# Two recurrent layers on one core: the norm's mean from split float32r parts, a stacked tail in the second product, and new written orders

**Profile.** The page is one execution under the profiler, slowest core; times in us unless marked ns, Lnnn a source line. Parts: engine busy times, 40 slices in busy tenths (PEclk is TensorE's granted clock), DMA queues, the critical chain, the costliest instruction groups (busy, mean ns, idle before and its releaser), DMA issues. The chain is left out here.

```text
span 4502.2 us, 90636 instructions
## 1 busy us (share of the span) xinstructions
PE 4329.1 (96%) x31384; PEld 2927.0 (65%) x31384; DVE 3480.2 (77%) x8566; ACT 3273.4 (73%) x7769; POOL 1363.7 (30%) x1829
## 2 busy tenths in 40 slices
PE   8899999999999998799999999999999999999988
PEld 7644444444444443577777777777777777777767
DVE  7699889999988984577777777777777777777745
ACT  2268778777777777587878787776877878787853
POOL 3212222222222222333333333333333333333303
PEclk9889999999999999799999999999999999999989
DMA  8823443333433331100000000010100000000007
GB/s 289 287 42 64 76 97 75 69 55 58 81 71 65 70 62 48 52 25 20 25 20 25 15 20 24 20 52 15 69 25 20 25 20 25 17 27 16 20 18 294
DMA packets 177900, 269.93 MB, mean 60 GB/s; under 512 B 79024, under 2 KB 105264, under 8 KB 176688
## 3 DMA queue, kind: packets, MB, share of 16 engines
q1 hardware_dynamic: 173344, 260.27, 21.3%
q10 hardware_dynamic: 4112, 4.00, 0.4%
HBM read 158.25 MB, written 105.38 MB: 59 GB/s over the span
## 5 line engine op out<-in xcount | busy, mean ns | idle before, releaser
L731 ACT ACTIVATE a_pt<-a_ring 128x512 f32<-128x512 f32 (+3 forms) x2560 | 1168.6, 546 | 335.1 <-PE a_ring L848 325.4
L781 DVE TENSOR_REDUCE a_mx<-a_ring 128x1 f32<-128x512 f32 (+2 forms) x1904 | 1156.8, 667 | 86.5 <-PE a_ring L862 62.7
L1145 POOL TENSOR_TENSOR l_rn<-l_ssm,l_half 128x8 f32<-128x8 f32 x256 | 431.0, 1684 | 1133.7 <-DVE l_ssm L1403 1133.7
L862 PE MATMUL a_ring<-s_ks,s_qs 48*128 48x512 f32 (+3 forms) x2560 | 618.4, 430 | 27.8 <-PEq L136 17.2
L886 PE MATMUL a_ot<-a_pt,a_vt 128*32 128x512 f32 (+3 forms) x5120 | 608.4, 550 | 2.1 <-POOL a_pt L671 1.0
L848 PE MATMUL a_ring<-s_qs,s_ks 49*128 49x512 f32 (+3 forms) x2560 | 605.0, 440 | 1.7 <-DVE a_mx L781 0.2
L1234 ACT ACTIVATE l_pr<-l_pr,l_negm 128x256 f32<-128x256 f32 (+1 forms) x1024 | 505.3, 503 | 2.8 <-DVE l_negm L1455 2.4
L862 PEld LDWEIGHTS a_ring<-s_ks,s_qs 48*128 48x128 f32 x2560 | 299.1, 192 | 308.8 <-DVE a_mx L781 137.0
L848 PEld LDWEIGHTS a_ring<-s_qs,s_ks 49*128 49x128 f32 x2560 | 282.1, 188 | 319.8 <-DVE a_mx L781 111.9
L1250 ACT ACTIVATE l_pr<-l_pr,l_rden 128x256 f32<-128x256 f32 (+1 forms) x1024 | 456.4, 505 | 24.7 <-DVE l_rden L1463 21.8
L1152 POOL TENSOR_TENSOR l_work<-l_work,e_rot 128x512 f32<-128x512 f32 x256 | 345.7, 1350 | 306.5 <-DVE l_work L1411 306.5
(11 more groups left out here) (167 smaller groups left out, 8913.5 us busy)
## 6 DMA issues: line engine op xcount, KB each, us to landing
qk_d<-p_parts SPq DMA_DIRECT2D x16, 2048.0 KB, 10.0
s_qs<-qk_d SPq DMA_DIRECT2D x180, 128.0 KB, 6.8
s_ks<-qk_d SPq DMA_DIRECT2D x180, 128.0 KB, 9.6
e_rot<-rot_s SPq DMA_DIRECT2D x32, 512.0 KB, 3.9
x_d<-l_dx SPq DMA_DIRECT2D x32, 512.0 KB, 2.7
e_xt<-x_d SPq DMA_DIRECT2D x24, 513.0 KB, 4.9
p_x_in<-x SPq DMA_DIRECT2D x16, 512.0 KB, 8.8
x_d<-p_xt SPq DMA_DIRECT2D x16, 512.0 KB, 4.9
```

What stands on the lines that cost most here:

```text
L731: act.activation(pt[:, (g * STEPS + s) % NPT, 2 * piece + f, q0:CHUNK], bank("step", g, k, f)[:, q0:CHUNK], ACT.Exp).then_inc(exp_done.sem, 1)
L781: dve.tensor_reduce(mx[:, pr, f:f + 1, t, kc], ring[:, banks[f], 0:w], AX.X, ALU.max)\
L862: mm = pe.matmul(bank("unit", G, n, f)[:, 0:w], qs[rows, v, pr, q0:q0 + P], ks[rows, v, pr, kc * CHUNK:kc * CHUNK + w], start=True, stop=k ...
L1145: pool.tensor_tensor(out=rn[:, a * HEADS:(a + 1) * HEADS], in0=ssm[:, a * HEADS:(a + 1) * HEADS], in1=half[:, 0:HEADS], op=ALU.pow).then_i ...
```

**Old kernel.**

- median of 3 runs: 4491.24 us (4490.78 to 4496.64)
- span of the profiled execution: 4502.2 us
- TensorE busy (PE): 4329.1 us, 96%
- VectorE busy (DVE): 3480.2 us, 77%
- ScalarE busy (ACT): 3273.4 us, 73%
- GpSimd busy (POOL): 1363.7 us, 30%
- first and last product of the layers: about 1803 and 4394 us after the start

**Computes.**

```python
xn = _layernorm(x)
s = attention(xn)                 # 16 heads of 16, causal, whole sequence, projections in and out
g = _silu(ffn(xn))                # DEPTH = 2 layers, below
return x + s * g

def _layer(x, wqkv, qs, ksc, wo, lg, lb, w1, b1, w2, b2):
    h = shift_token(x)            # second half of the columns comes from the token before
    q, k, v = jnp.split(h @ wqkv, 3, axis=-1)      # 8 heads of 64
    q, k = rotary_xpos(l2norm(q) * qs, l2norm(k) * ksc)
    o = local_attention(q, k, v)  # window 128, each tile looks at itself and the one before
    x = x + o @ wo
    h = shift_token(x)
    mu = h.mean(-1, keepdims=True)
    var = h.var(-1, keepdims=True)
    h = (h - mu) / jnp.sqrt(var + 1e-05) * lg + lb
    h = h @ w1 + b1
    a, g = jnp.split(h, 2, axis=-1)                # 682 columns each: five blocks of 128 and a tail of 42
    h = a * jax.nn.gelu(g, approximate=False)
    return x + h @ w2 + b2
```

**Patch.** The mean is made from float32r parts: ScalarE rounds x1 into `n_hi`, GpSimd subtracts that from x1 into `n_lo`, and four float32r products with a full 128x128 matrix of 1/256 replace the two float32 products. The high part of the tail of u lies in the lower rows of `u_tail` and its low part in the upper rows; the tail rows of w2 are put in both places, so that two products make what three made. The lists of TensorE, VectorE, ScalarE and GpSimd are written anew; SyncE's is as it was.

```diff
+        mean_sq = sb("mean_sq", [P, P], F32R)
+        u_tail = sb("u_tail", [P, CHUNK], F32R)
...
+            pool.memset(u_tail[:, :].bitcast(F32), 0.0).then_inc(init, 1)
+            pool.memset(mean_sq[:, :].bitcast(F32), 1.0 / DIM).then_inc(init, 1)
...
+            def low_x1(B, l, b, n, more):          # GpSimd
+                c, k = divmod(n, KT)
+                wait(pool, "x1_hi_ready", B, n + 1)
+                pool.tensor_tensor(out=n_lo[:, k], in0=x1[:, k, 1 - k:1 - k + CHUNK], in1=n_hi[:, k].bitcast(F32),
+                                   op=ALU.subtract).then_inc(S["x1_lo_ready"].sem, 1)
...
             def around(do, c):                     # GpSimd, new; elsewhere in it norms and cosines alternate in pairs
+                do("norms", 8 * c + 6)
+                do("low_x1", 2 * c - 2)
+                do("low_x1", 2 * c - 1)
+                do("norms", 8 * c + 7)
+                do("cosines", 8 * c + 6)
+                do("cosines", 8 * c + 7)
+                do("load", 2 * c + 2)
+                do("root", c - 1)
...
+            def high_x1(B, l, b, n, more):         # ScalarE
+                c, k = divmod(n, KT)
+                if k == 0:
+                    wait(act, "g_done", B, c * MT)
+                    wait(act, "a_done", B, c * (MT - 1))
+                wait(act, "x1_ready", B, n + 1)
+                act.activation(n_hi[:, k], x1[:, k, 1 - k:1 - k + CHUNK], ACT.Copy)\
+                   .then_inc(S["x1_hi_ready"].sem, 1)
...
             def high_u(B, l, b, k, more):          # ScalarE
-                act.activation(u_hi[rows, k % 2], gl[rows, k % 2], ACT.Copy).then_inc(S["u_hi_ready"].sem, 1)
+                high = u_tail[rows, :] if k % MT == MT - 1 else u_hi[rows, k % 2]
+                act.activation(high, gl[rows, k % 2], ACT.Copy).then_inc(S["u_hi_ready"].sem, 1)
...
             def low_u(B, l, b, k, more):           # VectorE
+                if k % MT == MT - 1:
+                    high, low_ = u_tail[rows, :], u_tail[gate_rows(k % MT)[0], :]
+                else:
+                    high, low_ = u_hi[rows, k % 2], u_lo[rows, k % 2]
...
             def mean(B, l, b, c, more):            # TensorE
-                wait(pe, "x1_ready", B, (c + 1) * KT)
-                products(net, [(mean_col[:, :].broadcast_to([P, P]), x1[:, 0, 1:]),
-                               (mean_col[:, :].broadcast_to([P, P]), x1[:, 1, 0:CHUNK])])\
+                wait(pe, "x1_lo_ready", B, (c + 1) * KT)
+                products(net, [(mean_sq[:, :], part[:, k]) for k in range(KT) for part in (n_hi, n_lo)])\
                     .then_inc(S["mean_done"].sem, 1)
...
             def net_out(B, l, b, k, more):         # TensorE
+                    if m == MT - 1:
+                        steps = [(w2_lo[:, m, cols], u_tail[:, :]), (w2_hi[:, m, cols], u_tail[:, :])]
+                    else:
+                        steps = three(w2_hi[:, m, cols], w2_lo[:, m, cols], u_hi[:, k % 2], u_lo[:, k % 2])
...
     w2[:HID] = a["L0_ffn_w2"].transpose(1, 0, 2)
+    w2[(MT - 1) * P + HALF:(MT - 1) * P + HALF + MTAIL] = w2[(MT - 1) * P:HID]
```

More of the change, by code:

```diff
@@ L1121, in _ @@
             pool.memset(mean_col[:, :], 1.0 / DIM).then_inc(init, 1)
-            pool.wait_ge(init, 3)
-            for n in ("h_ready", "rn_ready", "cos_ready", "rstd_ready"):
+            pool.memset(u_tail[:, :].bitcast(F32), 0.0).then_inc(init, 1)
+            pool.memset(mean_sq[:, :].bitcast(F32), 1.0 / DIM).then_inc(init, 1)
+            pool.wait_ge(init, 5)
+            for n in ("h_ready", "rn_ready", "cos_ready", "rstd_ready", "x1_lo_ready"):
                 S[n].open(pool)
@@ L1161, in around @@
             def around(do, c):
[L1162 to L1183, removed]
+                do("load", 2 * c + 1)
+                do("norms", 8 * c)
+                do("norms", 8 * c + 1)
+                do("cosines", 8 * c)
+                do("cosines", 8 * c + 1)
+                do("norms", 8 * c + 2)
+                do("norms", 8 * c + 3)
+                do("cosines", 8 * c + 2)
+                do("cosines", 8 * c + 3)
+                do("norms", 8 * c + 4)
+                do("norms", 8 * c + 5)
+                do("cosines", 8 * c + 4)
+                do("cosines", 8 * c + 5)
+                do("norms", 8 * c + 6)
[6 more added lines that the diff above has]
+                do("root", c - 1)
+            program(pool, dict(load=load, norms=norms, cosines=cosines, root=root, low_x1=low_x1),
+                    dict(low_x1=CPB * KT, load=CPB * KT, norms=2 * TILES, cosines=2 * TILES, root=CPB), around)
         @block.scalar
@@ L1308, in around @@
                 do("high_o", 4 * c - 1)
-                do("exps", 16 * c + 1)
-                do("keep_v", 4 * c + 2)
                 do("square", 8 * c + 6)
                 do("scale_p", 16 * c + 1)
+                do("exps", 16 * c + 2)
+                do("keep_v", 4 * c + 2)
                 do("keep_p", 16 * c)
-                do("exps", 16 * c + 2)
+                do("scale_p", 16 * c + 2)
                 do("high_q", 4 * c + 2)
                 do("keep_p", 16 * c + 1)
+                do("exps", 16 * c + 3)
@@ L1317, in around @@
                 do("square", 8 * c + 7)
-                do("exps", 16 * c + 3)
-                do("scale_p", 16 * c + 2)
+                do("high_x1", 2 * c - 2)
                 do("scale_p", 16 * c + 3)
+                do("high_x1", 2 * c - 1)
+                do("keep_p", 16 * c + 2)
                 do("high_k", 4 * c + 2)
+                do("keep_p", 16 * c + 3)
                 do("exps", 16 * c + 4)
-                do("keep_p", 16 * c + 2)
                 do("exps", 16 * c + 5)
                 do("squares", c - 1)
-                do("keep_p", 16 * c + 3)
+                do("load", c + 1)
@@ L1339, in around @@
-                do("gelu", 6 * c - 6)
+                do("exps", 16 * c + 6)
                 do("high_o", 4 * c)
                 do("high_q", 4 * c + 3)
+                do("exps", 16 * c + 7)
+                do("square", 8 * c + 8)
+                do("gelu", 6 * c - 6)
+                do("keep_p", 16 * c + 5)
+                do("scale_p", 16 * c + 6)
                 do("gelu", 6 * c - 5)
+                do("square", 8 * c + 9)
+                do("scale_p", 16 * c + 7)
+                do("keep_p", 16 * c + 6)
@@ L1360, in around @@
                 do("high_u", 6 * c - 1)
+                do("square", 8 * c + 10)
                 do("exps", 16 * c + 8)
+                do("square", 8 * c + 11)
                 do("exps", 16 * c + 9)
@@ L1375, in around @@
                 do("keep_p", 16 * c + 10)
+                do("square", 8 * c + 13)
                 do("exps", 16 * c + 12)
-                do("square", 8 * c + 13)
-            act.wait_ge(init, 3)
+                do("keep_p", 16 * c + 11)
+                do("exps", 16 * c + 13)
+                do("scale_p", 16 * c + 12)
+                do("keep_v", 4 * c + 5)
+                do("high_o", 4 * c + 2)
+                do("scale_p", 16 * c + 13)
+                do("keep_p", 16 * c + 12)
+                do("high_q", 4 * c + 5)
+                do("exps", 16 * c + 14)
+                do("exps", 16 * c + 15)
+                do("scale_p", 16 * c + 14)
+                do("keep_p", 16 * c + 13)
+                do("scale_p", 16 * c + 15)
+                do("high_k", 4 * c + 5)
+            act.wait_ge(init, 5)
             program(act, dict(
                 load=load, square=square, keep_v=keep_v, high_q=high_q, high_k=high_k, exps=exps, keep_p=keep_p,
-                scale_p=scale_p, high_o=high_o, squares=squares, high=high, gelu=gelu, high_u=high_u),
-                dict(load=CPB, square=2 * TILES, keep_v=TILES, high_q=TILES, high_k=TILES, exps=UNITS,
+                scale_p=scale_p, high_o=high_o, squares=squares, high=high, gelu=gelu, high_u=high_u,
+                high_x1=high_x1),
+                dict(high_x1=CPB * KT, load=CPB, square=2 * TILES, keep_v=TILES, high_q=TILES, high_k=TILES, exps=UNITS,
                      keep_p=UNITS, scale_p=UNITS, high_o=TILES, squares=CPB, high=CPB * KT, gelu=CPB * MT,
@@ L1523, in low_u @@
                 rows = gate_rows(k % MT)[1]
-                dve.tensor_tensor(out=u_lo[rows, k % 2], in0=gl[rows, k % 2], in1=u_hi[rows, k % 2].bitcast(F32),
+                if k % MT == MT - 1:
+                    high, low_ = u_tail[rows, :], u_tail[gate_rows(k % MT)[0], :]
+                else:
+                    high, low_ = u_hi[rows, k % 2], u_lo[rows, k % 2]
+                dve.tensor_tensor(out=low_, in0=gl[rows, k % 2], in1=high.bitcast(F32),
                                   op=ALU.subtract).then_inc(S["u_lo_ready"].sem, 1)
@@ L1534, in around @@
             def around(do, c):
[L1535 to L1559, removed]
@@ L1599, in around @@
-                do("normalise", 8 * c + 4)
-                do("divisors", 16 * c - 3)
-                do("maxima", 16 * c - 2)
```

(144 more changed lines are left out.)

116 lines of the change are left out of this document (22 added, 94 removed).

**Effect.** The kernel now needs 0.97% more time.

The kernel after took 4537.83 us (median; 4534.90 to 4545.91) against 4493.94 us for the kernel before in the same series: the ratio is 1.0097, 95% interval 1.0081 to 1.0113. The profiled execution of after spans 4533.2 us.

The account below looks back on a forecast made before the run. TensorE was taken to bound the stage of the two layers; 4491 us less 42 saved plus 10 given back made about 4459 us. The prediction was 4458 us, range 4440 to 4478 us.

Parts of the forecast that it names:

- its sum: Stage of the two layers: 4491 us less 42 saved plus 10 given back, about 4459 us.
- TensorE bounds the stage, so work taken out comes off the end nearly in full: Stage of the two layers: TensorE busy 496.07 of 500 us, so nearly all work removed from its queue shortens the time.
- The size of the saving: TensorE's mean and stacked tail: 27 us from the mean and 15 us from the tail over 32 chunks, together 42 us.
- The order around the spreading gives back 8 to 16 us: Between variance and spreading of 1/sigma: two weighing units instead of four, 0.5 us less cover, costing 8 to 16 us.
- The longer way to the mean is just covered: Before the mean: ScalarE's rounding and GpSimd's subtraction are just covered by work placed ahead; a few us allowed.
- VectorE, ScalarE and GpSimd have room for what they are given: Steady stretch of the stage: busy 377, 394 and 175 of 500 us, so these engines can take the added work.
- The sentence on the other side: Mean waits behind the norms' powers, late low parts delay queries and keys: 2 us or more a chunk, about 4513 us; 0.06 slower.

**Why the prediction was wrong.**

**The main cause of the 44 us.** The new orders make VectorE's rotations start together with GpSimd's cosine products and its low part of the input. A half rotation with both operands in SBUF then takes up to 1.53 us instead of 0.42; the mean in a 1000 us stretch went from 421 to 609 ns, 102 us over the stage, and the low parts of the keys behind them came late for TensorE, which waited 30.7 us more for them over the stage. With GpSimd's step kept at its length but most of its SBUF traffic left out, the kernel with the new orders took 4493 us instead of 4538, the time of the kernel before. With the cosine products simply cut short it took 4475 us, and the same cut in the old orders, where rotations don't collide, changed nothing (4498 against 4498). The prediction put this at nothing: its sum has no term for what the orders make two engines do at the same time. The Trainium skill, "SBUF — State Buffer", section "Who interferes with whom", says that a VectorE instruction with two SBUF inputs contends with a GpSimd instruction that reads SBUF. The trace agrees: all 130 long rotations overlap such an operation, while 349 of VectorE's maxima, with one operand in PSUM, overlap such operations too and take 419 ns, as the others do. The same page of the Trainium skill, section "SBUF: two separate sides", has the first of the two hold the shared ports for its whole instruction. That fits the 1.3 us products, but not the powers: 128 half rotations of the kernel before run beside a 1.64 us power over 128x8, and none takes over 0.43 us; there the measurement decides.

**"TensorE bounds the stage, so work taken out comes off the end nearly in full."** This step failed too. It was read from 496 busy us of 500. With the old orders kept and only TensorE's 39 us taken away, the kernel took 4496 us against 4498: nothing came off. The busy share hides two things. It mixes two halves of a chunk: in 27 us of network ScalarE was busy 14 us, in 35 us of softmax it was busy 34.2. And matmuls are drawn 0.39 us long at a distance of 0.23, so short waits don't show as idle time. The tail saves right ahead of the softmax half, and the wait for ScalarE's first scaled probabilities took back 21.6 us; the rest went to waits for squares and scores. These probabilities don't hang on TensorE's tail products: ScalarE waited for VectorE's first maxima (1.56 us idle in one chunk, 1.82 with the cheaper arithmetic), loaded a table for 1.28 us and then made the exponentials. That the saving met this wait is measured; that ScalarE paces the whole softmax half is argued from its busy share, as no step was taken from it there.

**The size of the saving.** Right: the mean fell from 1.81 to 1.03 us and the tail step by 0.44 us, 39 us for 42 forecast.

**"The order around the spreading gives back 8 to 16 us."** The cover shrank as forecast, by about 0.5 us a chunk, but the wait came out larger: 0.85 us in the median chunk, which had none before (27.7 against 10.6 us over the stage, 8.0 of the latter in one single wait). The same collision adds to it. VectorE reads the variance 1.03 us after TensorE's last product for it instead of 0.36, as a stretched rotation stands ahead, and GpSimd's power over 128x4 took 1.39 us instead of 1.01, as it started beside VectorE's 0.68 us addition of two SBUF operands. With the cosine products cut short VectorE reads it after 0.45 us, and the wait is 0.40 us, within the forecast, though the power still takes 1.39: there, as in the new lists in general, GpSimd starts the power 0.23 us behind VectorE's step, 0.89 in the old lists. The sum had put down 10 us for this and the longer way to the mean together, less than its own 8 to 16 and a few more; the difference is small beside the 80 us of the miss.

**"The longer way to the mean is just covered."** Right within a few us: the wait before the mean grew from 2.5 to 9.2 us.

**"VectorE, ScalarE and GpSimd have room for what they are given."** Room in busy time, yes; but for VectorE and GpSimd it matters when they use it, which no term of the sum asked. The sentence on the other side named late low parts of the keys, with about 4513 us and 0.06 as its chance. The late keys were there, 1.0 us a chunk, though not behind GpSimd's powers as it held.

**What stays open.** Without most of the collisions the new orders gain little, although TensorE has 39 us less to do. With short cosine products the kernel took 4475 us, 22 us less than the kernel before, but from one mean to the next, where the granted clock stayed at 2.4 GHz, it needs 78.43 us a chunk and the kernel before 78.41 (the kernel after 79.98): the steady chunk gains nothing, and by the profiles the gain lies in the start and the end of the stage. What holds the steady chunk at 78.4 us was not found. ScalarE's two added roundings of 0.63 us a chunk (40 us in all) and the longer wait at the spreading are candidates; neither was taken out by itself. The share of each of the other lists in the loss was not separated, and neither was that of the clock: in 26 steady chunks of the kernel after it stood at 1.2 GHz for 61 us instead of 10, with 14 us of the loss in the chunks where it fell.

**What to carry to other kernels.**

When written orders are changed, look at pairs of engines, not only at each engine's load: list where VectorE reads two SBUF operands while GpSimd works on SBUF, ask what stands behind them (10.8 us of stretched operations in the old orders cost no time), and compare the mean duration of one unchanged operation before and after. Before a saving on the busiest engine is put down in full, split the steady loop into its phases and see whether a second engine is full in the phase where the saving lies. And a step moved forward in an in-order list must have its input ready: with one early wait of up to 1.9 us a chunk put in front of a reciprocal the kernel took 46 us more.

**What the runs showed of the hardware.**

- A VectorE product of two SBUF operands over 128x256 takes 0.42 us alone and up to 1.53 us when a 1.3 us GpSimd product over 128x512 runs beside it. Beside a GpSimd power over 128x4 (1.0 us) or over 128x8 (1.64 us) it stays near 0.42. So it isn't enough that GpSimd is busy; the operations that stretched it move much SBUF data, and those that did not move little.
- It goes both ways: the same 128x4 power took 1.39 instead of 1.01 us when it started beside a VectorE addition of two SBUF operands over 128x512 (0.68 us).
- VectorE's maxima over 128x256, with one operand in PSUM, took 0.42 us beside the same GpSimd products.
- Four float32r products over 128x512 took 1.03 us with their entry, the two float32 products of the same size 1.81 us.
